# Attention's keys and queries in two row halves, with first scores twelve blocks ahead

### Which function is being tuned?

```python
q = jnp.einsum('bse,oe->bso', x, wq) + bq
qh = q.reshape(HEADS, b, s, hd)          # HEADS = 16, hd = 8, s = 256
kh = qh
vh = qh
scores = jnp.einsum('hbqd,hbkd->hbqk', qh, kh) * scale
attn = jax.nn.softmax(scores, axis=-1)
out = jnp.einsum('hbqk,hbkd->hbqd', attn, vh)
...
return jnp.einsum('bse,oe->bso', out, wu) + bu
```

### What was edited?

Each operand tile, 48 rows by 2 x 1024 before, becomes two row halves: rows 0 to 47 hold blocks 0 to 3 of a piece, and rows 64 to 111 blocks 4 to 7. Score and shift matmuls contract over the 48 rows of their half, no longer over 128. `pick` gets a copy in the upper half, and the split maxima are written twice so that their transpose has them in both halves. The values' matmuls take both halves in one product with a wider `join`. First scores are issued up to 12 blocks ahead of the second scores, 13 before. The transfers of a piece are 12 instead of 9, and the queries' image in DRAM is stored by halves.

```diff
-        KA = [ar.take((2, QUAD), BF16) for _ in range(DEPTH)]
-        QA = [ar.take((2 * QUAD,), BF16) for _ in range(DEPTH)]
+        KA = [ar.take((QUAD,), BF16) for _ in range(DEPTH)]
+        QA = [ar.take((QUAD,), BF16) for _ in range(DEPTH)]
...
-        QD = dram("QD", (NPC, 3, P, 2 * QT), BF16)
+        QD = dram("QD", (2, NPC, 3, P, QT), BF16)
...
         def scored(i):
-            return min(NS, i + PB + 6, PB + 2 * (i + 1))
+            return min(NS, i + PB + 5, PB + 2 * (i + 1))
...
         def queries(c, b):
-            return QA[c % DEPTH].rearrange("p (g b t) -> p b g t", g=AH, b=PB)[:, b]
+            return QA[c % DEPTH][own(b)].rearrange("p (g b t) -> p b g t", g=AH, b=4)[:, b % 4]

         def keys(c, rows, half, b):
-            return KA[c % DEPTH][0:rows, b // 4, :].rearrange("p (h x j) -> p h j x", h=2, j=4)[:, half, b % 4, :]
+            return KA[c % DEPTH][rows].rearrange("p (h x j) -> p h j x", h=2, j=4)[:, half, b % 4, :]
+
+        def own(b):
+            return slice(b // 4 * HALF, b // 4 * HALF + KR)
...
         def load_kq(sp, n, c):
-            kr = KD[2 * c:2 * c + 2].rearrange("q a (d g) t -> (a d) q (g t)", g=AH)
-            qr = QD[c].rearrange("a (d g) t -> (a d) (g t)", g=AH)
-            for lo, hi, a in ((0, 24, 0), (24, 40, 0), (40, 48, 0)):
-                sp.dma_start(KA[c % DEPTH][lo:hi, :, :], kr[a:a + hi - lo, :, :]
-                             ).then_inc(S["a_kq%d" % (c % DEPTH)], 16)
-            for lo, hi, a in ((0, 8, 0), (8, 16, 0), (16, 24, 0), (24, 32, 8), (32, 40, 8), (40, 48, 16)):
-                sp.dma_start(QA[c % DEPTH][lo:hi, :], qr[a:a + hi - lo, :]).then_inc(S["a_kq%d" % (c % DEPTH)], 16)
+            for q in range(2):
+                kr = KD[2 * c + q].rearrange("a (d g) t -> (a d) (g t)", g=AH)
+                for lo, rows in ((0, 24), (24, 16), (40, 8)):
+                    at = q * HALF + lo
+                    sp.dma_start(KA[c % DEPTH][at:at + rows, :], kr[0:rows, :]
+                                 ).then_inc(S["a_kq%d" % (c % DEPTH)], 16)
+                for lo, copies, a in ((0, 3, 0), (24, 2, 1), (40, 1, 2)):
+                    at = q * HALF + lo
+                    part = QD[q, c, a].rearrange("(d g) t -> d (g t)", g=AH)
+                    sp.dma_start(QA[c % DEPTH][at:at + copies * AD, :],
+                                 part.rearrange("(o d) t -> o d t", o=1).broadcast_to([copies, AD, QUAD])
+                                 ).then_inc(S["a_kq%d" % (c % DEPTH)], 16)
...
-                sp.dma_start(QD.rearrange("c a p t -> p (c a) t"), QP.rearrange("p c a t -> p (c a) t")
-                             ).then_inc(S["a_qd"], 16)
+                for r in range(2):
+                    sp.dma_start(QD[r].rearrange("c a p t -> p (c a) t"),
+                                 QP[:, :, :, r * QT:(r + 1) * QT].rearrange("p c a t -> p (c a) t")
+                                 ).then_inc(S["a_qd"], 16)
...
         def values(c):
-                for b in range(PB):
+                for b in range(PB // 2):
                     for h in range(2):
                         j = b * 2 + h
-                        mm = pe.matmul(side_bank(c)[:, j * AD:(j + 1) * AD], keys(c, 3 * AD, h, b),
-                                       join[0:3 * AD, :], start=True, stop=True)
+                        mm = pe.matmul(side_bank(c)[:, 2 * j * AD:2 * (j + 1) * AD], keys(c, slice(0, P), h, b),
+                                       join[:, :], start=True, stop=True)
...
-                    mm = pe.matmul(score_bank(c, b)[:, h * 256:(h + 1) * 256], keys(c, P, h, b),
+                    mm = pe.matmul(score_bank(c, b)[:, h * 256:(h + 1) * 256], keys(c, own(b), h, b),
                                    queries(c, b), start=True, stop=True)
...
-                    pe.matmul(o[:, h * 256:(h + 1) * 256], keys(c, P, h, b), queries(c, b), start=(h == 0),
+                    pe.matmul(o[:, h * 256:(h + 1) * 256], keys(c, own(b), h, b), queries(c, b), start=(h == 0),
                               stop=False, skip_group_check=True)
...
                     mm = pe.matmul(o.rearrange("p (h q t) -> p q h t", h=2, q=2)[:, q],
-                                   pick[:, q * PB + b:q * PB + b + 1].broadcast_to([P, P]),
-                                   MP[c % 2].rearrange("p (o t) -> p o t", o=1).broadcast_to([P, 2, P]),
+                                   pick[own(b), q * PB + b:q * PB + b + 1].broadcast_to([KR, P]),
+                                   MP[c % 2][own(b)].rearrange("p (o t) -> p o t", o=1).broadcast_to([KR, 2, P]),
                                    start=False, stop=True, skip_group_check=True)
```

More of the change, by code:

```diff
@@ L122, in build @@
         pick = sb("pick", [P, 2 * PB], BF16)
-        join = sb("join", [P, AD], BF16)
+        join = sb("join", [P, 2 * AD], BF16)
         tri = sb("tri", [P, P], BF16)
@@ L1034, in pieces @@
                 if lo == 0:
-                    sp.wait_ge(S["a_qd"], 64 * (n + 1))
+                    sp.wait_ge(S["a_qd"], 80 * (n + 1))
                 for c in range(lo, lo + 2):
@@ L1076, in values @@
                     dve.wait_ge(S["a_slot"], NS * n + PB * (c - 1) + 3)
-                dve.tensor_copy(VA[c % 2].rearrange("p b h w -> p (b h) w")[:, :, 0:AD],
-                                side_bank(c).rearrange("p (b d) -> p b d", d=AD)).then_inc(S["a_va"], 1)
+                dve.tensor_copy(VA[c % 2].rearrange("p (q b) h w -> p q (b h) w", q=2)[:, :, :, 0:AD],
+                                side_bank(c).rearrange("p (b q d) -> p q b d", q=2, d=AD)).then_inc(S["a_va"], 1)
             def maxima(c, b):
@@ L1093, in split, with twice @@
                 m, parts = mx[c % 2].rearrange("p a b -> p (a b)"), MS[c % 2]
-                ch.link(dve.tensor_scalar(parts[:, 0, :], m, -1.0, None, ALU.mult))
+                both = parts.rearrange("p (u a) m -> p u a m", u=2)
+                def twice(v):
+                    return v.rearrange("p (o m) -> p o m", o=1).broadcast_to([P, 2, 2 * PB])
+                ch.link(dve.tensor_scalar(both[:, :, 0, :], twice(m), -1.0, None, ALU.mult))
                 ch.link(dve.scalar_tensor_tensor(mrest, m, -1.0, parts[:, 0, :], ALU.mult, ALU.subtract))
-                ch.link(dve.tensor_copy(parts[:, 1, :], mrest))
-                dve.tensor_tensor(parts[:, 2, :], mrest, parts[:, 1, :], ALU.subtract).then_inc(S["a_ms"], 1)
+                ch.link(dve.tensor_copy(both[:, :, 1, :], twice(mrest)))
+                dve.tensor_tensor(both[:, :, 2, :], twice(mrest), both[:, :, 1, :],
+                                  ALU.subtract).then_inc(S["a_ms"], 1)
             if beside is None:
@@ L1161, in scores @@
                 if b == 0:
-                    pe.wait_ge(S["a_kq%d" % (c % DEPTH)], 16 * 9 * (NPC // DEPTH * n + c // DEPTH + 1))
+                    pe.wait_ge(S["a_kq%d" % (c % DEPTH)], 16 * 12 * (NPC // DEPTH * n + c // DEPTH + 1))
                 if c >= 1:
@@ L2119, in lights @@
                     if R.has(-1):
-                        b.put((16, lambda: hold(act, S["a_qd"], 64 * (R.g(-1) + 1))),
+                        b.put((16, lambda: hold(act, S["a_qd"], 80 * (R.g(-1) + 1))),
                               (16, lambda: hold(act, S["a_kp"], 3 * (R.g(-1) + 1))))
@@ L2320, in round_pe @@
             rounds(pe, one)
-        ONES = 4 * DEPTH + 2 * 4
+        ONES = 2 * DEPTH + 2 * 4
         def ones_pool(pool):
@@ L2330, in operands @@
                 for k in range(DEPTH):
[L2331 to L2334, removed]
+                    f = KA[k].bitcast(F32)
+                    ch.link(pool.memset(f[32:64, :], 0.0))
+                    ch.link(pool.memset(f[64:P, :], 0.0))
             def rest():
@@ L2508, in _ @@
             ch.step(pool.memset(pick[:, :], 0.0))
+            ch.step(pool.memset(join[:, :], 0.0))
             ch.step(pool.memset(anti, 0.0))
@@ L2542, in _ @@
             ch.wait()
[L2543 to L2549, removed]
+            halves = [(u * HALF, slice(u * HALF, u * HALF + MROWS), slice(u * HALF, u * HALF + 3 * AD),
+                       slice(u * AD, (u + 1) * AD)) for u in range(2)]
+            for o, r, k, w in halves:
+                ch.step(pool.tensor_tensor(pick[r, :], identb[r, o:o + 2 * PB],
+                                           identb[r, o + 2 * PB:o + 4 * PB], ALU.add))
+                ch.step(pool.tensor_tensor(join[k, w], identb[k, o:o + AD], identb[k, o + AD:o + 2 * AD], ALU.add))
+            ch.wait()
+            for o, r, k, w in halves:
+                ch.step(pool.tensor_tensor(pick[r, :], pick[r, :], identb[r, o + 4 * PB:o + 6 * PB], ALU.add))
+                ch.step(pool.tensor_tensor(join[k, w], join[k, w], identb[k, o + 2 * AD:o + 3 * AD], ALU.add))
+            ch.wait()
             ch.step(pool.memset(xnT[:, 0:D], 0.0))
```

### What did one profiled run look like?

The page is one execution under the profiler, slowest core; times in us unless marked ns, Lnnn a source line. Parts: engine busy times, 40 slices in busy tenths (PEclk is TensorE's granted clock), DMA queues, the critical chain, the costliest instruction groups (busy, mean ns, idle before and its releaser), DMA issues.

```text
span 2493.4 us, 39494 instructions
## 1 busy us (share of the span) xinstructions
PE 2034.5 (82%) x13898; PEld 1600.0 (64%) x13898; DVE 1425.7 (57%) x4130; ACT 1235.5 (50%) x2670; POOL 648.7 (26%) x663
## 2 busy tenths in 40 slices
PE   2777772587878788998899889989988999788884
PEld 2666551476657556875787578657866876665764
DVE  5887626453556665565656665656575356346522
ACT  3776413443446456555545554555455546345421
POOL 3111003232221132233223332332233224022052
PEclk9988975798999899999999999999999999889997
DMA  7100000112121211322132213212222312312121
GB/s 240 43 1 1 2 1 1 31 52 66 57 56 33 70 49 55 89 58 64 40 91 61 65 42 84 70 53 62 66 70 61 89 50 64 89 31 59 41 63 47
DMA packets 228950, 141.33 MB, mean 57 GB/s; under 512 B 116489, under 2 KB 206732, under 8 KB 228754
## 3 DMA queue, kind: packets, MB, share of 16 engines
q1 hardware_dynamic: 174320, 85.60, 13.6%
q0 software_dynamic: 16960, 34.74, 4.6%
q10 hardware_dynamic: 37474, 18.46, 2.6%
HBM read 82.48 MB, written 57.16 MB: 56 GB/s over the span
## 4 chain that ended last, share of the span: by engine, by line
PE 50%; DVE 24%; ACT 11%; issue 6%; DMA 4%; POOL 2%; SPq 2%; ACTq 0%; POOLq 0%; DVEq 0%
PE PS L908 16%; PE PS L876 8%; DVE AR L1085 3%; PE PS L1207 3%; PE PS L1170 3%; PE PS L1188 3%; PE PS L1193 2%; ACT AR L1141 2%; DVE small L332 2%; PE PS L1437 2%; ACT AR L362 2%; ACT AR L837 2%; DVE xnT L1269 1%; PE PS L911 1%; DVE AR L795 1%
## 5 line engine op out<-in xcount | busy, mean ns | idle before, releaser
L908 PE MATMUL PS<-AR,W 128*128 128x256 f32 x2560 | 641.2, 398 | 21.6 <-DVE AR L795 15.6
L795 DVE TENSOR_TENSOR AR<-AR,PS 128x512 f32<-128x512 f32 (+1 forms) x384 | 228.3, 596 | 642.5 <-ACT AR L837 513.8
L908 PEld LDWEIGHTS PS<-AR,W 128*128 128x128 f32 x2560 | 489.5, 200 | 90.3 <-issue 17.0
L837 ACT ACTIVATE AR<-PS 128x512 f32<-128x512 f32 (+1 forms) x384 | 201.0, 525 | 545.0 <-PE PS L908 427.6
L1085 DVE TENSOR_REDUCE AR<-PS 128x2 f32<-128x512 f32 x512 | 336.8, 687 | 158.7 <-PE PS L1170 154.4
L1141 ACT ACTIVATE AR<-PS 128x512 f32<-128x512 f32 x512 | 303.7, 600 | 233.5 <-PE PS L1193 229.0
L876 PE MATMUL PS<-AR,WO 128*128 128x256 f32 (+1 forms) x1536 | 356.9, 382 | 0.0
L876 PEld LDWEIGHTS PS<-AR,WO 128*128 128x128 f32 (+1 forms) x1536 | 295.0, 193 | 42.5
L1170 PE MATMUL PS<-AR 128*128 128x256 bf16 x1024 | 204.5, 287 | 41.4 <-DVE AR L1085 25.2
L743 POOL DMA_INDIRECT AR<-YE,gidx1c x128 | 129.1, 1009 | 381.7 <-issue 280.9
L743 POOL DMA_INDIRECT AR<-YE,gidx x128 | 128.4, 1003 | 346.8 <-ACT AR L1141 307.1
(11 more groups left out here) (361 smaller groups left out, 2850.0 us busy)
## 6 DMA issues: line engine op xcount, KB each, us to landing
AR<-XE SPq DMA_DIRECT2D x128, 128.0 KB
YE<-AR ACTq DMA_DIRECT2D x128, 128.0 KB
AR<-QD SPq DMA_DIRECT2D x384, 32.0 KB
QD<-AR SPq DMA_DIRECT2D x8, 768.0 KB, 5.4
AR<-KD SPq DMA_DIRECT2D x64, 96.0 KB
W<-in_L_ffn_w_kernel_dram SPq DMA_DIRECT2D x2, 2560.0 KB, 13.2
OD<-AR SPq DMA_DIRECT2D x128, 36.0 KB
X<-in_L_attn_dense_dram SPq DMA_DIRECT2D x8, 512.0 KB, 4.3
```

The source lines that it names most:

```text
L795: ins = dve.tensor_tensor(hf[:, cols], gl[i % 2][:, cols], H[:, 2 * (i % 2) + 1, cols], ALU.mult)
L837: ins = act.activation(gl[i % 2][:, cols], H[:, 2 * (i % 2), cols], ACT.Gelu_apprx_tanh)
L908: mm = pe.matmul(H[:, b0, b * CAP:(b + 1) * CAP], w0[:, e, hb * P:(hb + 1) * P], xeT[e % 2], start=True, stop=True)
```

### How fast was the old version?

| | |
|---|---|
| time, median of 3 (lowest to highest) | 2500.16 us (2493.75 to 2506.59) |
| span of the profiled execution | 2493.4 us |
| TensorE matmul busy | 2034.5 us (82%) |
| VectorE busy | 1425.7 us (57%) |
| ScalarE busy | 1235.5 us (50%) |
| GpSimd busy | 648.7 us (26%) |
| attention stage, 1093 to 1175 us (82 us): TensorE, VectorE, ScalarE busy | 73.4, 56.2, 50.3 us |
| the same stage, granted clock of TensorE | 0.96 |
| first scores' wait for the query transfers, whole span | 19.8 us, 7 times |

### What happened to the run time?

The edit cost 6.7% of the run time.

The changed kernel takes 2662.62 us (2654.52 to 2685.01, median of 4) against 2501.39 us (2493.75 to 2506.59) for the kernel before on the same chip: ratio 1.0669, 95% interval 1.0617 to 1.0721. It is slower by 6.7%, and far outside the predicted range.

What follows compares the result with a forecast made beforehand. TensorE was taken to set the attention stage's pace, but not alone. Savings of 6.6 and 0.9 us less costs of 3.1 and 0.5 were put at 4 to 4.5 us per group, 35 over eight: 2465 us, between 2425 and 2505.

Steps and rivals of the forecast that it cites:

- Matmuls of the two halves run side by side, four steps for six per block: Attention stage's score and shift matmuls: one hides at each of two borders, 0.21 us per block, at most 12 us.
- A third of the 20 us that scores and shifts have on the chain goes: Attention stage's chain of waits: first scores, second scores and shifts have 20 us of 82; 6.6 us saved per group.
- TensorE shares the chain with VectorE and ScalarE: Attention stage's chain of waits: besides TensorE, VectorE's maxima have 12.3% and ScalarE's exponentials 9.6%.
- Eight matmuls of values instead of sixteen, 0.9 us per group: Values' matmuls in the attention stage: at 35 ns each, half of their 2.3% of the chain is saved, 0.9 us.
- the shorter lead of first scores, 12 blocks instead of 13, costs 0.5 us: Attention stage: a piece's last maximum comes one block closer to its transpose, costing some 0.5 us.
- New switches between tile heights, 3.1 us per group: TensorE: 15 new switches in the stage and 16 around first scores among the experts cost 3.1 us.
- Smaller pieces in the transfers are hidden: Transfers of the pieces: their smaller size was taken as hidden, with no cost counted.
- The sum: All terms per group: about 4 to 4.5 us saved, 35 us over eight groups, giving 2465 us.
- The strongest way to the other side: Attention stage: matmuls of the halves don't overlap; about 2 us a group slower, 2520 us; 0.16 for slower.

### Why was the prediction wrong?

The prediction was 2465 us, 1.4% faster; the kernel became 6.7% slower (ratio 1.0669). It held that TensorE sets the pace in the attention stage but not alone, that matmuls of two row halves would hide behind each other, and it took every duration from rows at the full clock.

**The main cause of the outcome is TensorE's granted clock, which fell when the score and shift matmuls used 48 rows of the array instead of 128.** In the third attention stage the clock was 0.96 before the change and 0.50 after it, 1.2 GHz instead of 2.4, and the stage went from 77.8 to 97.6 us; the eight stages together account for 119.4 of the 174.1 us that the profiled execution gained. With nothing but the contraction of the old kernel cut from 128 to 48 rows, with no halves, no pairs and no other transfers, the clock was 0.50 in the same stage and the kernel took 2833.91 us against 2496.45. With the changed kernel's contraction put back to 128 rows alone (each score is then the sum of two blocks', so only its time counts) the clock was 0.98 there and the kernel took 2528.26 us, 134.4 us less, of the 161.2 us that the change had cost. The 80 rows of zeros that the old kernel multiplied were not idle weight: with them the clock stayed up.

Point by point:

- *Matmuls of the two halves run side by side, four steps for six per block.* Right in kind, and nearly in number: in the third stage 99 of 350 score and shift matmuls start within 40 ns of the one before, 1.7 per block where 2 were expected. At the low clock the pairs keep the damage down: with both kernels at 0.50 in the third stage, the old kernel with 48 rows and no pairs took 118.1 us, the changed one 97.6.
- *A third of the 20 us that scores and shifts have on the chain goes.* This is the step that failed. It took 0.11 us per step as given, but after the change a step takes 0.21 us, so even four steps take 0.84 us where six took 0.66. And the products, which the change doesn't touch, slowed with the rest: sixteen of them take 1.87 us where they took 1.00.
- *TensorE shares the chain with VectorE and ScalarE.* True of the old stage. At the low clock it hardly does: TensorE was busy for 95.3 of 97.6 us in the third stage, so its slower steps set the stage's length.
- *Eight matmuls of values instead of sixteen, 0.9 us per group; the shorter lead of first scores, 12 blocks instead of 13, costs 0.5 us.* With the full contraction back, and both of these in place, the stages sum to 617.9 us against 628.5, 1.3 us per group less. The lead's cost can be seen in the waits: the transposes of the maxima waited 27.9 us for VectorE over the whole kernel where they waited 22.6, 0.7 us more per group (the maxima written twice are in that too). So both terms have the right sign and about the right size, and the values may have saved nearer to 2 us (1.3 + 0.7, an estimate). The two weren't tried apart.
- *New switches between tile heights, 3.1 us per group.* Not measured in sum. With the shifts alone at 128 rows, a shift starts 0.20 us after the 48-row score ahead of it, where it starts 0.10 us after it when both have 48 rows, at the full clock in both cases: 0.10 us per switch, as the prediction took it.
- *Smaller pieces in the transfers are hidden.* Wrong, and the second cause, by the waits. First scores waited 42.9 us for the queries' transfers, 13.4 before. On the queue that issues them a piece takes 6.0 us instead of 3.1, and the store of the queries ahead of it 3.35 us instead of 0.47. With the contraction at 128 rows and the new transfers left in, the kernel was 1.3% slower than before (interval 1.0 to 1.6%): the stages took 10.6 us less, the stretches between them 37.7 us more, of which 26.8 us are such waits. No run has the old transfers with the row halves, so this share is read from waits and not from a time. The clock has its part between the stages as well: in the old kernel with 48 rows, its transfers untouched, these stretches took 17.1 us more.
- *The sum.* The prediction's terms, 6.6 + 0.9 - 3.1 - 0.5, come to 3.9 us per group, so 31 us, and not to 4 to 4.5 and 35. Its 35 ns per matmul of the values isn't 0.69 us over 16, which is 43 ns; it fits the starts, 0.56 us without the switch back. Neither slip changes the forecast's sign.
- *The strongest way to the other side.* It was sought in pairs that don't form, at 2520 us. The clock wasn't among the risks: the 0.96 of the old stage was taken as given.

More busy time did not bring the higher clock: with 128 rows TensorE was busy for 70.2 of 77.8 us at 0.96, with 48 rows in the same kernel for 117.8 of 118.1 us at 0.50. The Trainium skill, "TensorE: Matmul & The Clock Gate", Part 1, says that a gate sets the clock by how busy the engine has been recently. The two levels agree with this trace, but the busy time of the instructions doesn't, since the stage with more of it had the low clock. The measurement decides, and in these kernels the rows in use made the difference.

Open: what pairing would bring at the full clock. No run had the pairs of all blocks and the full clock together; the changed kernel's seventh stage, at 0.83, took 70.8 us against 69.9 at 0.95 before. The nearest to it is the last stage with the shifts alone at 128 rows: with 77 pairs and a clock of 0.93 it took 77.8 us, and with all at 128 rows and no pairs, at 0.96, 77.2 us. No gain from pairs can be seen there. Why the clock stayed at 0.83 in the seventh stage of the changed kernel alone is open too. How much of the loss at 48 rows belongs to the array's division, beside the number of rows, wasn't separated either, since 48 rows fit in a half in every run here.

### What carries over to other kernels?

Before a contraction is cut to its useful rows, look at the granted clock of the stage and ask what else in it uses all rows of the array. The loss of the clock slows everything on TensorE: here a step went from 0.11 to 0.21 us and the untouched products from 1.00 to 1.87 us for sixteen, and the stretches between the stages paid as well. Try the cut alone first: one kernel with the rows cut and nothing else moved tells in one run whether the clock holds. And where transfers are split or copied on the way and a consumer waits for the first of them, count the issue time on the queue, that of the stores ahead included, and not only the bytes.

### What did the runs show of the hardware?

- The granted clock of a stage went with the rows that its score and shift matmuls used: in the old kernel 0.95 to 1.00 at 128 rows, 0.82 to 0.96 at 96, 0.50 to 0.52 at 48, with the same instructions in the same order. In the changed kernel it was 0.92 to 1.00 at 128 rows, 0.77 to 0.93 with the shifts at 128 and the scores at 48 in halves, and 0.50 to 0.61 with all at 48 in halves, but 0.83 in one stage.
- Rows of zeros went with a high clock too: rows 48 to 127 held only zeros in the kernel before, and the clock was 0.95 or more; with these rows left out it was 0.50 to 0.52.
- Two matmuls on different row halves and different PSUM banks run side by side: 99 of 350 in a stage start within 40 ns of the one before, half of these within 7 ns, and in the timeline shown the weight loads start 10 ns apart.
- The queries' transfers in the form that repeats the source took 0.70 us to issue with three copies, 0.62 with two and 0.43 with one (medians of 128 each), where the plain ones took 0.30. The store of the queries in two halves held the queue for 3.35 us where the whole one took 0.47.
